# A decoder layer on one Trainium2 chip: products and maxima of the next chunk moved ahead of the low parts of features

## The edit

On VectorE the maxima of the next chunk's first pairs and the weighed feature scores (`features_part`) of this chunk's first pairs (one of chunk 0, two of every other) are taken at the end of the chunk before, ahead of the low parts of the features. On ScalarE the exponentials of the first two pairs go to the end of the chunk before as well. Fillers leave s of chunk 2, sg of chunks 1 and 2 and the last pT; others come in front of mkT and kfT of chunk 0 and pT of chunk 2, ahead of the wait on the data. The second low part of expert 0's weights leaves step 5 of the last chunk for the place behind its eighth step.

```diff
--- before.py
+++ after.py
@@ -45,8 +45,9 @@
 CTX_STEPS = (0, 1, 4, 5)
 STEPS = HP + 3
 AHEAD = 2
-
-OPENED = {(1, 0): (1, 1), (NT - 1, HP - 1): (NT - 1, HP - 3)}
+LEAD = {0: 1, 1: 2, 2: 2, 3: 2}
+
+OPENED = {(1, 0): (1, 1), (2, 0): (2, 1), (NT - 1, HP - 1): (NT - 1, HP - 3)}
 LN2_STEP = 6
 
 GATE_STEP, LOG_STEP, SCAN_STEP, FLOOR_STEP = 2, 3, 4, 6
@@ -244,7 +245,7 @@
 
 
 
-FILLERS = {("x1T", 0): 5, ("s", 1, 0): 6, ("sg", 0, 0): 5, ("s", 2, 0): 8, ("sg", 1, 0): 6, ("sg", 2, 0): 6, ("pT", 1, 1): 6, ("pT", NT - 1, HP - 3): 8, ("pT", NT - 1, HP - 1): 8,
+FILLERS = {("x1T", 0): 5, ("mkT",): 9, ("kfT", 0): 8, ("s", 1, 0): 6, ("sg", 0, 0): 5, ("pT", 1, 1): 8, ("pT", 2, 1): 8, ("pT", NT - 1, HP - 3): 8,
            ("x2T", NT - 2): 16, ("x2T", NT - 1): 16, ("x3T", 0): 28, ("x3T", 1): 5, ("up", 0): 6, ("rowT", 1): 13, ("x3T", 2): 13}
 
 CONSTS_READY = 8
@@ -1014,8 +1015,10 @@
                         a = slots(c)
                         src = bank("pT", c, s - 2)[:, 0:2 * a * P].rearrange("p (h s n) -> p h s n", h=2, s=a)
                         nc.scalar.activation(PT[:, s % 2, :, 0:a, :], src, ACT.Copy).then_inc(evac_of("pT", c, s - 2), 1)
-                    if s < HP and not last:
+                    if (0 if c == 0 else AHEAD) <= s < HP and not last:
                         scores_exp(c + 1, s)
+                    if s == HP + 1 and c + 2 < NT:
+                        scores_exp(c + 2, 0)
                     for d, w in features_of_step(c, s):
                         features_high(d, w)
                     if s == HP - 1 and not last:
@@ -1028,6 +1031,8 @@
                 wait_full(act, "pv", c)
                 nc.scalar.activation(OT, bank("pv", c)[:, :].rearrange("p (g n) -> p g n", g=NG), ACT.Copy)\
                   .then_inc(evac_of("pv", c), 1)
+                if c + 2 < NT:
+                    scores_exp(c + 2, 1)
             for name in BETWEEN:
                 late(name)
                 if name in SPLIT_BESIDE:
@@ -1450,6 +1455,8 @@
             scale_exponents(0)
             denominator(0)
             scales(0)
+            maxima(1, 0)
+            features_part(0, 0)
             features_low(1, 0)
             features_low(1, 1)
             for c in range(NT):
@@ -1461,30 +1468,36 @@
                         far_features(c)
                     if s == LN2_STEP and c:
                         residual(c - 1)
-                    if not last:
+                    if not last and s >= LEAD[c]:
                         maxima(c + 1, s)
                     if s == HP - 1 and not last:
                         scale_exponents(c + 1)
-                    features_part(c, s)
+                    if s >= LEAD[c]:
+                        features_part(c, s)
                     if s == AHEAD and c >= 2:
                         far_part(c)
                     for d, w in features_of_step(c, s):
                         features_low(d, w)
-                    if last and s in (2, 5):
-                        weights_low(0, s // 3)
+                    if last and s == 2:
+                        weights_low(0, 0)
                     if last and s == SCAN_STEP:
                         gates(0)
                 if not last:
                     denominator(c + 1)
                     scales(c + 1)
+                    for u in range(LEAD[c + 1]):
+                        if c + 2 < NT:
+                            maxima(c + 2, u)
+                        features_part(c + 1, u)
+                        for d, w in features_of_step(c, HP + u):
+                            features_low(d, w)
                 if c and not last:
                     normalize_chunk(c - 1)
-                for s in range(HP, STEPS):
-                    for d, w in features_of_step(c, s):
-                        features_low(d, w)
             for s in LAST_STEPS:
                 for name in LAST_STEPS[s]:
                     late(name)
+                if s == HP:
+                    weights_low(0, 1)
             for name in BETWEEN:
                 late(name)
             for n, (u, j) in enumerate(FFN_STEPS):
@@ -1566,11 +1579,11 @@
                 name, f = (("qfT", qf), ("kfT", kf))[w]
                 if w == 0:
                     pe.wait_ge(qf_ready, c + 1)
-                elif c == 0:
-                    pe.wait_ge(kf0_ready, 1)
-                else:
+                elif c:
                     pe.wait_ge(kf_ready, c)
                 dst = begin(name, c)
+                if (w, c) == (1, 0):
+                    pe.wait_ge(kf0_ready, 1)
                 for g in range(NG):
                     ins = nc.tensor.transpose(dst[:, g * P:(g + 1) * P],
                                               f[:, c, g, :, :].rearrange("p m h -> p (m h)"), ident[:, :])
@@ -1868,8 +1881,9 @@
             pe.wait_ge(consts_ready, CONSTS_READY)
             pe.wait_ge(qkv_cleared, 3)
             scores(0, 0)
+            mk_dst = begin("mkT")
             pe.wait_ge(mk_ready, 1)
-            end(nc.tensor.transpose(begin("mkT")[0:H, 0:P], mk1[:, :], ident[:, :]), "mkT")
+            end(nc.tensor.transpose(mk_dst[0:H, 0:P], mk1[:, :], ident[:, :]), "mkT")
             pe.wait_ge(wv_loaded, 16)
             project("v", 0)
             pe.wait_ge(kmax_diag, 1)
```

## The computation

```python
def layer(x, ctx):
    x = x + attention(layernorm(x))
    x = x + mlstm(layernorm(x), ctx, ctx)
    return x + experts(layernorm(x))

def attention(x):                      # 16 heads of 16, M = 24 features, window 128
    q, k, v = heads(x @ Wqkv.T + b)
    q_prime, k_prime = exp(feature logits - stabilizer) + 1e-4
    g = relu(q_prime @ k_prime.T * SCALE + mask)      # feature scores inside the window
    l = q @ k.T * SCALE + mask                        # local scores
    g_scale = exp(global_scale - log_norm)            # log_norm joins both sums
    out = (softmax(l - log_norm) - g * g_scale) @ v + global_out * g_scale
    return out @ out_w.T + out_b

def experts(x):                        # 8 experts, 256 -> 1024 -> 256
    w = sigmoid(x @ Wg + bg); w = w * (w > 0.5)
    return sum_e w[:, e] * (relu(x @ W1[e] + b1[e]) @ W2[e] + b2[e])
```

## The kernel as it stood

| what | value |
| --- | --- |
| time, median of 3 runs | 383.38 us (383.23 to 383.76) |
| the profiled execution's own time | 383.45 us |
| span of its slowest core | 381.6 us |
| spans of the eight cores | 378.1 to 381.6 us |
| mean granted TensorE clock of the cores | 0.978 to 0.986 of full speed |
| busy, slowest core | TensorE 93%, VectorE 60%, ScalarE 54%, GpSimd 25% |
| the chain that ended last | TensorE 70%, VectorE 14%, ScalarE 7%, GpSimd 4%, issue 3% |

### Its profile

One profiled execution on the slowest core, in us unless ns is written; L12 is line 12 of the kernel. 1 busy time (PEld: TensorE's weight loads), 2 busy tenths in 40 slices (PEclk: granted clock), 3 DMA queues, 4 the chain that ended last, 5 costly groups with the idle time before them and its releaser, 6 DMA issues.

```text
span 381.5 us, 6456 instructions; the slowest of 8 cores (378.1 to 381.6 us)
## 1 busy us (share of the span) xinstructions
PE 354.1 (93%) x2367; PEld 301.9 (79%) x2367; DVE 227.9 (60%) x498; ACT 206.8 (54%) x455; POOL 95.2 (25%) x134
## 2 busy tenths in 40 slices
PE   6998778899898799989999999999999999999995
PEld 4576566776766688778999999889898898889894
DVE  5597986676876916974457337652646536465423
ACT  4544677665744434128344557765656556466341
POOL 8422743362734536643312000000000000000000
PEclk9996999999999969998999999999999999999999
DMA  6357697545873201212300003342331413300001
GB/s 140 65 137 167 150 207 136 133 104 128 223 156 96 82 15 56 75 37 60 108 2 1 2 0 112 112 138 84 110 110 41 135 48 110 112 1 2 1 2 55
DMA packets 29665, 32.88 MB, mean 86 GB/s; under 512 B 7369, under 2 KB 25745, under 8 KB 29634
## 3 DMA queue, kind: packets, MB, share of 16 engines
q1 hardware_dynamic: 28800, 31.42, 31.8%
q10 hardware_dynamic: 834, 1.05, 1.1%
HBM read 26.24 MB, written 4.85 MB: 81 GB/s over the span
## 4 chain that ended last, share of the span: by engine, by line
PE 70%; DVE 14%; ACT 7%; POOL 4%; issue 3%; POOLq 0%; DVEq 0%
PE bankA L1818 10%; PE bankB L1838 7%; PE bankC L1818 7%; PE bankC L1838 6%; PE bankB L1818 6%; PE bankE L1838 5%; PE bankD L1838 5%; PE bankC L1619 3%; ACT E L865 2%; PE bankE L1584 2%; PE bankD L1630 2%; PE bankD L1729 2%; PE bankB L1542 1%; PE bankA L1714 1%; POOL E L780 1%
## 5 line engine op out<-in xcount | busy, mean ns | idle before, releaser
L1492 DVE TENSOR_TENSOR hidr<-kf,hidr 128x512 fp32r<-128x512 f32 x64 | 44.6, 696 | 88.3 <-ACT kf L1046 88.2
L780 POOL TENSOR_TENSOR E<-E,GP 128x512 f32<-128x512 f32 (+1 forms) x32 | 37.4, 1172 | 47.4 <-DVE GP L1201 47.0
L1818 PE MATMUL bankA<-qkhl,split 128*128 128x512 f32 (+1 forms) x192 | 44.0, 367 | 0.0
L1044 ACT ACTIVATE hidr<-bankA,b1p 128x512 fp32r<-128x512 f32 (+1 forms) x32 | 20.3, 635 | 37.3 <-PE bankA L1818 37.3
L1818 PEld LDWEIGHTS bankA<-qkhl,split 128*128 128x128 f32 x192 | 31.3, 189 | 4.9 <-issue 0.3
L1838 PEld LDWEIGHTS bankB<-split,hidr 128*128 128x128 f32 x240 | 32.0, 189 | 3.4 <-DVE hidr L1492 1.4
L1838 PE MATMUL bankB<-split,hidr 128*128 128x256 f32 x240 | 33.9, 282 | 0.7 <-DVE hidr L1492 0.7
L1838 PE MATMUL bankC<-split,hidr 128*128 128x256 f32 x240 | 33.9, 282 | 0.0
L1016 ACT ACTIVATE GP<-bankC 128x512 f32<-128x512 f32 (+1 forms) x32 | 17.5, 546 | 25.1 <-PE bankC L1619 24.7
L1838 PEld LDWEIGHTS bankC<-split,hidr 128*128 128x128 f32 x240 | 31.0, 191 | 0.1
L1818 PE MATMUL bankC<-qkhl,split 128*128 128x256 f32 (+1 forms) x144 | 29.7, 351 | 0.0
(11 more groups left out here) (324 smaller groups left out, 736.1 us busy)
## 6 DMA issues: line engine op xcount, KB each, us to landing
wraw<-in_w SPq DMA_DIRECT2D x16, 512.0 KB, 4.1
qk_tm<-in_w SPq DMA_DIRECT2D x8, 512.0 KB, 3.6
wqkv_sb<-in_w SPq DMA_DIRECT2D x8, 512.0 KB, 4.0
f_dram<-split SPq DMA_DIRECT2D x14, 192.0 KB, 3.1
split<-f_dram SPq DMA_DIRECT2D x14, 192.0 KB
split<-qk_dram SPq DMA_DIRECT2D x12, 128.0 KB, 3.3
split<-f_dram SPq DMA_DIRECT2D x14, 96.0 KB
qk_dram<-qkhl_late SPq DMA_DIRECT2D x2, 512.0 KB, 7.3
```

The costliest lines, as they stand in the source:

```text
L780: nc.gpsimd.tensor_tensor(e, e, GW[:, u % 2, :, 0:slots(c), :], ALU.add).then_inc(p_ready, 1)
L1044: nc.scalar.activation(hidr[:, n % RING, 0, i * w:(i + 1) * w], bank("up", n)[:, i * w:(i + 1) * w], ACT.Relu, bias=b1p[:, e, k:k + 1])
L1492: nc.vector.tensor_tensor(hidr[:, n % RING, 1, :], hid[:, n % RING, :], hidr[:, n % RING, 0, :].bitcast(F32), ALU.subtract).then_inc(hid_s ...
L1818: ins = nc.tensor.matmul(dst[:, o:o + chunks * P], w1p[e % 2][w][:, c, k * P:(k + 1) * P], x3[s][:, c, tokens], start=m == 0, stop=m == le ...
```

## A guess before measuring

With products ahead of the low parts, GpSimd adds some 3 us sooner and TensorE becomes the limit, with its own list and ScalarE's copies. The terms sum to -5.6 us, giving 377.8 us, range 374.3 to 381.8.

## On the chip

Change in run time: -1.2%.

The changed kernel takes 379.25 us (median of 4 runs, 377.54 to 380.91) against 383.31 us; the ratio is 0.9883, with a 95% interval of 0.9856 to 0.9910, so it is 4.1 us faster by the medians and 4.5 us by the ratio.

The account below looks back on a forecast made before the run.

Parts of the forecast that it names:

- Start: Start of the kernel, 34 to 38 us: new fillers ahead of mkT and kfT may hold the clock up, partly delaying their turns; -0.8 us.
- End of chunk 0: Fillers of 1.39 and 1.05 us leave the chain, two more before a later turn cost 0.35; net -2.1 us.
- Ends of chunks 1 and 2: Chunk 1: 1.05 us leaves, 8 fillers put back 1.39, earlier products close the wait, -0.8; chunk 2: TensorE's own work, 0.
- Last chunk, the sum of 2.12 us: Last chunk: this sum ran beside the low part that now moves, so it may fall towards 1.3 us; -0.6 us.
- Last chunk, the fillers of 2.56 us: Eight fillers at 137.52, at half clock, leave; a part returns as waiting or a longer low clock; -1.3 us.
- The way to the other side: Two chunk ends: without removed fillers, some 6 us half clock costs about 3 us more each; near 386 us; slower 0.11.

## Afterwards

### Why the prediction was right in sign and range, and where its steps missed

The forecast was 377.8 us, 374.3 to 381.8; measured were 379.25 us, 4.1 us faster instead of 5.6. That the total came so near is in part luck: some steps gave 3.6 us more than forecast and others cost 5.5 us more. Main cause of the measured gain: the fillers. With the new fillers and the old order the kernel took 0.9852 of the time before (0.9787 to 0.9918), as little as with the whole change (0.9883). With the new order, the moved low part and the old fillers it took 0.9970 (0.9928 to 1.0013), no gain that can be told. That is a balance: in this kernel a median core turns the output of chunk 0 2.7 us later than before, but needs 42.4 us instead of 44.4 from there to the output of chunk 2 and 23.8 instead of 27.6 from there to that of chunk 3. The loss is the lead in chunk 0. Taking it alone out of the changed kernel gave 0.9769 (0.9711 to 0.9827), so this one pair costs 1.14%, 4.4 us. The steps in the order of the kernel, on the slowest core:

- Start, forecast -0.8 us because fillers would hold the clock up from 31 to 38 us: wrong. The granted clock there did rise from 0.50 to 1.00, but the half clock only moved, to between 40 and 47 us, and the context's first turn, which comes after both, was no sooner: 50.7 us in the median of the cores with the new fillers and the old order, 50.6 before. Taking these fillers out of the changed kernel made no difference that can be told (0.9867, interval 0.9790 to 0.9943, beside 0.9883).
- Chunk 0, not in the sum at all: this is the step that failed. The change puts one maximum and one product ahead of the low parts of chunk 1's features. They wait for TensorE's scores, which stand behind eleven fillers (how the lead would do without these was not run), so the low parts come later, bank E is freed later, and the context's first turn waits 1.99 us instead of 0.68, with all of TensorE's list behind it. Then the granted clock falls to half between 50 and 68 us on seven of eight cores (0.52 from 54 to 66 us on the slowest, where TensorE is busy for all 12.00 us, against 10.11 at full clock before). Chunk 0's seventh pair is turned 4.7 us later than before (69.46 against 64.72). Without this lead the turn waits 0.61 us, one core of eight is at half clock there, and that pair is turned at 65.31. Most of the loss is the half clock: from the context's first turn to chunk 0's output, the core of the changed kernel that kept its clock needs 18.5 us, and the five that were longest at half clock 22.0 to 22.1. The lead as the cause is shown: in the profiles of the five kernels that have it, the turn waits 1.99 us on all 40 cores and 30 of them fall to half clock in chunk 0, and in the three without it the wait is at most 0.68 us and 2 of 24 fall. That the half clock comes from this one wait is argued from what precedes it, since ten cores had the same wait and kept their clock.
- End of chunk 0, forecast -2.1 us: right in kind, too small. From the turn of the seventh pair to the first turn of chunk 1 the kernel takes 6.30 us instead of 9.64, -3.3: the two groups of fillers (2.44 us) and the wait behind the low parts both go, although eight fillers of 1.61 us in front of chunk 1's turns now stand on the chain, where six stood off it before.
- Ends of chunks 1 and 2, forecast -0.8 and 0: -1.1 and -0.4. As forecast, GpSimd's first sum of chunk 2 came sooner (92.67 instead of 95.23, 2.6 us; the forecast said some 3), and TensorE's list was the limit: eight fillers of 1.59 us stand on the chain in front of that turn, which comes at 96.96 instead of 96.66.
- Last chunk, the sum of 2.12 us, forecast -0.6: -0.8, the mechanism was right. Before, the low part of expert 0's weights ran on VectorE from 130.03 to 131.25 us, and GpSimd's sum, begun at 130.26, took 2.11 us; with the low part moved it takes 1.27, and put back at step 5 it takes 2.11 again. The Trainium skill, page "SBUF — State Buffer", section "SBUF: two separate sides", says that a VectorE operation with two inputs in SBUF and a GpSimd operation that reads SBUF hold a shared pair of ports in turn, whichever comes first, and the other is blocked. The trace agrees: both of the low part's inputs lie in SBUF, and the sum is longer by 0.84 us, close to the 0.99 us that it overlaps.
- Last chunk, the fillers of 2.56 us, forecast -1.3: -2.8 from the sixth pair's turn to the fillers ahead of x2 (9.27 instead of 12.04 us), but not because the fillers left. The new order and the moved low part, with the old fillers still there, already bring the stretch from chunk 2's output to chunk 3's from 27.6 to 23.8 us in the median of the cores; one core of eight is at half clock in it, and the fillers take 1.40 us. Without them, as in the changed kernel, it is 23.9: the three cores that keep their clock need 22.4 us, the five that fall to half clock 23.9 to 24.0. So on these five the fillers' 1.40 us came back whole as a lower clock, where the forecast had allowed for a part: the term gave next to nothing by itself. What shortened the half clock (0.51 of the clock from 133 to 140 us before, 0.76 after on the slowest core and 1.00 on three others) is mainly the moved low part: put back at step 5, all eight cores were at half clock there instead of five, that stretch took 2.1 us more, and the kernel 0.44% (1.7 us) more, though with intervals that overlap (0.9893 to 0.9962 beside 0.9856 to 0.9910). The lead in the last chunk has no share that can be told: without it the ratio was 0.9866 and the stretch 23.2 us.
- The way to the other side, half clock of some 6 us at two chunk ends for want of the removed fillers, near 386 us: a half clock came, of up to 13 us, but in the middle of chunk 0, and from the new order, for with the new order and the old fillers seven cores of eight had it, and with the new fillers and the old order one.

The sum on the slowest core is +4.7 - 3.3 - 1.1 - 0.4 - 0.8 - 2.8 - 0.6 = -4.3 us of span, the last -0.6 behind the chunks. Against the forecast, the chunk ends and the last chunk gave 3.6 us more (8.4 instead of 4.8), and the start and chunk 0 cost 4.7 us instead of giving 0.8.

### What to carry to other kernels

Before an instruction is moved ahead in an in-order list, look at what the instructions that it overtakes release: here a product taken ahead let GpSimd's first sum begin 0.6 us sooner (51.09 instead of 51.73 us), but it held back the low part that frees a bank, and TensorE's whole list stood behind that bank. Apply such a lead place by place and time each place by itself, since one bad place cost 4.4 us and hid the gain of the others. Fillers on the chain are work like any other, and whether one is worth its time depends on the clock behind it: in the last chunk eight of them cost 1.40 us and seven cores of eight stayed at full clock, and without them five cores lost as much to half clock. Where eight cores run the same program, the cores that lose their clock set the time, so read the clock of all of them.

### What the runs showed of the hardware

The granted clock of the same program differs from core to core in where it falls: in the changed kernel it stayed at 1.00 from 54 to 66 us on one core and was about half for most of that stretch on others, and spans reached from 373.1 to 377.3 us with mean clocks of 0.991 to 0.968. With the new order and the old fillers single cores reached from 373.7 to 383.4 us, and the time, which takes the slowest, hid 3 us that a median core had gained. Adding fillers at one place moved the half clock to a later place (from 31 to 37 us to 41 to 45 us) rather than away.
